# Four reorderings in a two-layer transformer kernel: W1 copy, second pair of tiles, last PSUM bank, threshold update

**Trace summary.** The page is one execution under the profiler, slowest core; times in us unless marked ns, Lnnn a source line. Parts: engine busy times, 40 slices in busy tenths (PEclk is TensorE's granted clock), DMA queues, the critical chain, the costliest instruction groups (busy, mean ns, idle before and its releaser), DMA issues.

```text
span 779.3 us, 19644 instructions
## 1 busy us (share of the span) xinstructions
PE 734.8 (94%) x6336; PEld 653.9 (84%) x6336; DVE 567.9 (73%) x1265; ACT 397.4 (51%) x873; POOL 453.8 (58%) x577
## 2 busy tenths in 40 slices
PE   6999999999999999999996999899989889999994
PEld 4888854989999999999986999777778678888983
DVE  5878863887787776777748778389899766677642
ACT  5445444444544444544533888546668564544411
POOL 3777767998867776985422223023367635666363
PEclk9999999999999999999998999989999999999998
DMA  9799653344444434433149886235447765666342
GB/s 252 218 267 276 195 131 95 89 137 128 114 118 121 122 103 128 132 112 96 62 138 277 266 278 218 58 69 115 107 98 177 214 229 132 146 145 148 58 52 30
DMA packets 151106, 113.99 MB, mean 146 GB/s; under 512 B 59360, under 2 KB 141283, under 8 KB 151013
## 3 DMA queue, kind: packets, MB, share of 16 engines
q1 hardware_dynamic: 137812, 86.94, 40.4%
q0 software_dynamic: 12624, 25.35, 13.1%
q10 hardware_dynamic: 576, 0.53, 0.4%
HBM read 68.68 MB, written 40.80 MB: 140 GB/s over the span
## 4 chain that ended last, share of the span: by engine, by line
PE 78%; DVE 12%; issue 4%; ACT 3%; POOL 1%; DVEq 1%; DMA 0%; POOLq 0%; ACTq 0%
PE bank L864 13%; PE bank L1134 11%; PE banks L882 10%; PE bank L935 6%; PE banks L1145 5%; PE banks L738 4%; PE banks L803 3%; PE bank L745 3%; PE banks L952 3%; PE banks L792 3%; DVE rw L1687 2%; PE bank L1041 2%; PE bank L1024 2%; PE bank L851 1%; DVE rt L1679 1%
## 5 line engine op out<-in xcount | busy, mean ns | idle before, releaser
L864 PE MATMUL bank<-rw,rt 128*128 128x128 f32 x1136 | 139.8, 276 | 4.9 <-DVE rt L1679 4.0
L864 PEld LDWEIGHTS bank<-rw,rt 128*128 128x128 f32 x1136 | 132.5, 192 | 8.1 <-DVE rt L1679 6.6
L882 PE MATMUL banks<-r_split,rt_split 128*128 x852 | 118.8, 289 | 0.1
L2131 POOL DMA_INDIRECT ults_by_choice_and_token<-rw,y_id x71 | 79.6, 1121 | 61.2 <-ACT rw L1297 54.3
L882 PEld LDWEIGHTS banks<-r_split,rt_split 128*128 128x128 f32 x852 | 106.1, 191 | 0.3 <-issue 0.3
L1290 ACT ACTIVATE rt_split<-rw 128x512 fp32r<-128x512 f32 x71 | 44.7, 630 | 102.3 <-DVE rw L1687 100.7
L1693 DVE TENSOR_TENSOR rt_split<-rw,rt_split 128x512 fp32r<-128x512 f32 x71 | 60.3, 849 | 48.7 <-ACT rt_split L1290 48.7
L1134 PE MATMUL bank<-r_split 128*128 128x512 f32 x384 | 89.6, 391 | 1.3 <-issue 1.1
L1687 DVE TENSOR_TENSOR rw<-rw 128x512 f32<-128x512 f32 x71 | 76.8, 1082 | 18.8 <-ACT rw L1284 18.3
L1134 PEld LDWEIGHTS bank<-r_split 128*128 128x128 f32 x384 | 71.5, 188 | 16.3 <-issue 1.9
L2230 POOL DMA_INDIRECT out_x<-r,idx x32 | 50.2, 1568 | 53.1 <-DVE r L1989 45.3
(11 more groups left out here) (253 smaller groups left out, 1569.7 us busy)
## 6 DMA issues: line engine op xcount, KB each, us to landing
rt<-in_w SPq DMA_DIRECT2D x24, 512.0 KB, 4.8
rw<-rows_by_expert SPq DMA_DIRECT2D x71, 128.0 KB
r<-in_w SPq DMA_DIRECT2D x16, 512.0 KB, 7.2
rt<-ults_by_choice_and_token SPq DMA_DIRECT2D x32, 256.0 KB, 3.6
rw<-in_x SPq DMA_DIRECT2D x16, 256.0 KB, 5.2
rw<-in_sin_q SPq DMA_DIRECT2D x32, 128.0 KB
rw<-x_layer SPq DMA_DIRECT2D x16, 256.0 KB
x_plus_bias<-rw SPq DMA_DIRECT2D x16, 256.0 KB, 2.9
```

Source lines behind the costliest of these rows:

```text
L864: last = pe.matmul(bank[1 + t % 2][:, k * P:(k + 1) * P], c_w1[:, t % 2, c, k * P:(k + 1) * P], c_xT[:, t % 2, c, :], start=c == 0, stop=c ...
L882: last = pe.matmul(bank[6 + t % 2][:, 0:D], h[:, t % XB, c, :], w[:, ds(e2, 1), o + c * D:o + (c + 1) * D], start=n == 0, stop=n == 3 * HC ...
L2131: pool.indirect_dma_start(y0_d[:, :], bass.IndirectOffsetOnAxis(y_id[:, t:t + 1].bitcast(I32), 0), c_y[:, t % XB, :], None, bounds_check=l ...
```

**Starting point.**

| what | value |
|---|---|
| time, median of 3 (lowest to highest) | 781.14 us (780.14 to 783.71) |
| profiled execution, its own time | 781.04 us |
| its span in the profile | 779.3 us |
| busy: TensorE matmul | 734.8 us (94%) |
| busy: VectorE | 567.9 us (73%) |
| busy: ScalarE | 397.4 us (51%) |
| busy: GpSimd | 453.8 us (58%) |
| chain that ended last, by engine | TensorE 78%, VectorE 12%, issue 4%, ScalarE 3% |
| expert steps, layer 0 | about 133 to 400 us |
| last attention tiles, start of the projections | about 400 to 426 us |
| block attention with the search | about 497 to 558 us |

**Task.**

```python
xn = layernorm(x)
x = x + L0_attn(xn) + L0_ffn(xn)     # attention without softmax, rotary, 16 heads; 8 experts, 2 per token:
                                     # y = square(relu(xn @ w1[e])) @ w2[e], weighted by softmax of the top 2
xn = layernorm(x)
x = x + L1_attn(xn) + L1_ffn(xn)
# L1_attn: 8 heads, blocks of 64: probs = softmax(q k^T / sqrt(32)); out = probs @ v; out @ Wo + bo
# L1_ffn: each of 8 experts takes its 512 tokens of highest score (4096 / 8); silu(x W1) * (x W3) @ W2
```

**Change tried.** VectorE's expert loop calls `copy_w1(t)` ahead of `low0(t - 2)`. The first transpose of the projections stands after the attention of tile 29 instead of after tile 31, and VectorE's sums and moments of the second pair stand between its last `add_attention` calls. The last unit's queries and keys go to banks 2 and 1 instead of 2 and 3, and TensorE waits for four copies fewer before the search. In each tile `judge` stands ahead of the reciprocal.

```diff
-            def queries_keys(v, halves=range(2)):
+            def queries_keys(v, halves=range(2), banks=(2, 3)):
...
-                                last = pe.matmul(bank[2 + b][:, j % 2 * D:(j % 2 + 1) * D], w[:, c, j * P:(j + 1) * P],
+                                last = pe.matmul(bank[banks[b]][:, j % 2 * D:(j % 2 + 1) * D], w[:, c, j * P:(j + 1) * P],
...
                 if i == NE:
                     bias_of_values()
-            transpose_unit(Unit(0, 0, 2))
+                elif i == NT - 3:
+                    transpose_unit(Unit(0, 0, 2))
...
             scores(Step(0, 0))
-            queries_keys(last_u, [1])
+            queries_keys(last_u, [1], (2, 1))
             arrive(pe)
-            pe.wait_ge(qk1_sb, 4 * NU)
+            pe.wait_ge(qk1_sb, 4 * NU - 4)
...
-            def keep_queries_keys(v):
+            def keep_queries_keys(v, banks=(2, 3)):
...
-            keep_queries_keys(last_u)
+            keep_queries_keys(last_u, (2, 1))
...
             for t in range(2, ST0 + 2):
-                low0(t - 2)
                 if t < ST0:
                     copy_w1(t)
+                low0(t - 2)
...
-                elif i == NE + 10:
-                    moments_unit(0)
-                elif i == NE + 11:
-                    scale_unit(0)
+                elif i in (NE + 10, NE + 13):
+                    moments_unit((i - NE) // 13)
+                elif i in (NE + 11, NE + 14):
+                    scale_unit((i - NE) // 14)
+                if i in (NE + 11, NE + 12):
+                    combine(1, i - NE - 11)
             for u in range(NU + 1):
-                if 1 <= u < NU:
+                if 2 <= u < NU:
                     combine(u, 0)
                     combine(u, 1)
                     moments_unit(u)
...
                     dve.tensor_reduce(e_mx.rearrange("p (g j) -> p g j", g=4), sv, AX, ALU.max).then_inc(mx_r, 1)
+                    if search:
+                        judge(2 * s.t)
                     if VS <= s.back(2).t < VP:
...
                         dve.reciprocal(e_rc[:, b.par, :].unsqueeze(2), e_av[:, b.par, :, DK:VC]).then_inc(rc_r, 1)
                     if search:
-                        judge(2 * s.t)
                         propose(2 * s.t + 1, 1)
```

More of the change, by code:

```diff
@@ L1335, in normal_unit @@
                                    bias=d_nm[:, v.k % 2, i:i + 1], scale=d_rs[:, v.k % 2, i:i + 1]).then_inc(xn_r, 1)
-            def keep_queries_keys(v):
+            def keep_queries_keys(v, banks=(2, 3)):
                 for j in range(2 * DC):
                     act.wait_ge(qk1_ps, 2 * v.u + j // 2 + 1)
-                    act.activation(qk_all[:, j, ds(2 * P * v.u, 2 * P)], bank[2 + j // 2][:, j % 2 * D:(j % 2 + 1) * D],
+                    act.activation(qk_all[:, j, ds(2 * P * v.u, 2 * P)], bank[banks[j // 2]][:, j % 2 * D:(j % 2 + 1) * D],
                                    ACT.Identity, bias=bqk1_s[:, j:j + 1]).then_inc(qk1_sb, 1)
```

**Predicted.** The prediction took TensorE to bound the kernel in all four places; 3.8 + 2.2 + 0.7 + 2.7 = 9.4 us off 781.1 gave 771.7, put at 772.0 us for losses at the joints, range 767.5 to 777.0.

**Outcome.** Faster: a run takes 1.7% less time than it did.

The changed kernel takes 767.87 us (median of 4, 767.73 to 768.04), the kernel before in the same comparison 781.52 us. The ratio is 0.9834, 95% interval 0.9818 to 0.985: faster by 1.7%, 13.65 us. The predicted time was 772.0 us; the time lies at the low end of the range.

A forecast was written before the change was run, and what follows sets the result against it.

The forecast's parts named there:

- The W1 copy: Expert loop: copied ahead of the low part, it runs in VectorE's idle time; 3.8 of TensorE's 4.0 us wait won.
- 0.7 us earlier in each step: Expert loop: the copy of W1, ahead of the low part's subtraction, runs in VectorE's idle time, 0.7 us earlier per step.
- The low part is needed only steps later: Expert loop: claim that the low part, now behind the copy of W1, is needed only steps later; no size of its own.
- The second pair: Start of the projections: TensorE waited 5.0 us for its normalised rows; second transpose at about 419.1 instead of 421.28, 2.2 us.
- The last bank: Search start: first count no longer waits 0.93 us for ScalarE's copies; 0.9 us earlier, table load hides some, 0.7 us.
- The threshold update (judge) ahead of the reciprocal: Search tiles: update ends before GpSimd starts, 0.42 us in 11 tiles; TensorE becomes the bound, so 0.25 us each, 2.7 us.
- The forecast slower case: Expert loop: copy meets GpSimd's products, about 2.4 instead of 0.8 us in ten steps; time near 786; slower given 0.03.
- Only the holes that TensorE waits in can be given back: All four places of the change: TensorE is nearly always busy, so only its program's waits can be won; no separate size.

**Why the prediction was right in direction and too small in size.**

The main cause of the measured 13.65 us is the copy of W1 put ahead of the low part, which fills time in which VectorE had stood idle in each of the 71 expert steps. Alone it took the kernel from 780.71 to 772.31 us, 8.4 us, of which the trace places 7.1 us in the expert steps; the rest came with a shorter stretch of low granted clock later on. With the copy in its new place but VectorE made to idle again, the kernel took 779.14 us and the steps gave back 5.7 of the 7.1 us. The measured time lies 0.4 us inside the forecast range, though the largest term of its sum was little more than half of what it measured.

- **The W1 copy, predicted 3.8 us, measured 7.1 us in the steps: the term that was mis-sized.** The mechanism was right. The size was taken from the six gaps of 4.0 us in which TensorE's matmuls stood idle before the W1 products. The weight loads of the same products had ten gaps of 6.6 us. A matmul's interval in this profile is modelled and overlaps its neighbours; four of the ten gaps left no idle time before a matmul, and the other six left 0.24 us less. Two more runs bear it out. With the copy ahead but the idle time put back, the steps took 5.7 us longer than with the copy ahead alone; the weight loads waited 4.7 us for the copy, the matmuls 2.3 us. With the low part put off by a step, the steps took 9.9 us longer than with the copy ahead alone; the second product's weight loads waited 9.2 us, its matmuls 6.7 us. The Trainium skill says of busy time, in "Perfetto Trace Analysis", section "Identifying the Most-Contended Engine", that matmul busy share is not a good measure of how close a kernel is to its roofline, because pipelined matmuls look smaller in the trace, and it names the busy share of weight loads (with the share of peak FLOPs) instead. The idle time measured here leans the same way.
- **Where the copy's gain lies.** The forecast spoke of 0.7 us earlier in each step. In the 36 steps from 179.8 to 313.9 us VectorE idled 24.4 us before the change and nothing was won there: these steps took 134.1 us with both kernels. All 7.1 us are in 19 steps before and behind them, and the weight loads' ten waits lie in these.
- **"The low part is needed only steps later".** That is more than the trace gives: the low part ended a median of 3.3 us before the second product's weight loads, about one step of TensorE (3.4 to 4.3 us), and as much after the change. It was enough for the move of one operation, but not for more. With the low part a full step later, and the copy in its old place, the weight loads of the second product waited 9.2 us for it and the kernel took 784.5 us, against 780.55 before.
- **The second pair, whose sums moved in between the last attention sums, predicted 2.2 us, measured 3.1 us in the trace and 2.3 us as the median of the part alone.** Two effects were missed that partly cancel. The shorter wait, 0.81 us instead of 4.95 us, kept the granted clock at 1.00, so 24 products took 3.08 us instead of 4.49 us: 1.4 us. The transpose came earlier than reckoned too; the first product gained 3.2 us. Against this, the next three pairs came 5.2 to 5.3 us apart instead of 4.71 us, which cost 1.5 us, 1.3 us of it seen as waits of the weight loads for rows and ScalarE's copies. In the trace VectorE starts the third pair's sums at 411.50 us, behind the first pair's low part (410.90 us); that this order is the cause was not tried.
- **The last bank, which frees the first count of the search from waiting for ScalarE's copies, predicted 0.7 us.** The first count gained 0.7 us on the products ahead of it, from 10.2 to 10.9 us. This part wasn't run alone, and in the profiled executions 0.3 us were lost again before tile 5. The stretch of low clock was 10.2 us long in both, but ended 13.9 us after the first count before and 14.8 us after it now; that this cost the 0.3 us is not shown.
- **The threshold update (judge) ahead of the reciprocal, predicted 2.7 us, measured 1.9 us in the search and 0.6 us behind it.** The collision was read rightly: the update fell from 0.64 to 0.22 us, since GpSimd's product now starts behind it. A limit by VectorE alone would have given 0.42 us a tile; it is 0.20 us, since VectorE now waits 0.36 us for the second count, as the prediction said it would and at 0.25 us had put slightly too high. The 0.6 us lie between the last count and the experts of layer 1, and the kernel with judge first alone has them too (67.2 us there against 67.8 us before); how they come about was not looked into.
- **The forecast slower case**, a copy that meets GpSimd's work more often, came in part: the copy's mean rose from 894 to 1048 ns, and seven copies took 2.3 to 2.8 us where two had taken over 2.4 us before. But they fell into time that the new order had freed, and no W1 product waited. By its own terms, ten steps of 1.5 us on 781.1 us less the other gains of 5.6 us, that case would have been 790.5 us and not 786.
- **"Only the holes that TensorE waits in can be given back".** Of the 13.0 us, 9.7 us are idle time of TensorE (44.5 us before, 34.8 us after) and 3.3 us are busy time (734.8 and 731.5 us). The 1.4 us of the 24 products at the higher clock are a part of it.

The sum was 9.4 us and the trace shows 13.0: 3.3 us more from the copy, 0.9 us more from the pair, 0.2 us less from judge, and 0.3 us lost early in the search; this adds up to 13.1 us with rounding. The three parts run alone add up to 8.4 + 2.3 + 2.3 = 13.0 us, and with the 0.7 us of the bank to 13.7 us. That this meets the measured 13.65 us so closely is partly chance, as the 8.4 us hold some 1.3 us that came with the clock; within that, the parts hardly help or hinder one another.

**What to carry to other kernels.**

Before sizing a wait of TensorE, add up the idle time of its weight loads as well as that of its matmuls; where they differed here, the weight loads' was the nearer one each time (6.6 against 4.0 us where 7.1 us were won). Idle time of another engine says where something can be moved to, not what it is worth: half of VectorE's 48.7 us was worth nothing. When an in-order engine waits for a short result of another in every step, put an operation with no such need into that gap, but move each one by no more than its consumer leaves. And keep register loads ahead of waits: in this kernel a wait placed ahead of one, instead of behind it, cost 36 us.

**What the runs showed of the hardware.**

**The clock after a hole.** A wait of TensorE of 4.95 us, behind four transposes, took the granted clock to 0.50 of full speed about 2 us after it began (at 418.4 us), and the clock was back at 1.00 only after 3.9 us of dense products (at 425.2 us), and after 4.7 us in the kernel with the W1 copy moved alone. A wait of 0.81 us left it at 1.00. The Trainium skill describes a gate between 1.2 and 2.4 GHz that closes after idleness and opens after sustained work, in "TensorE: Matmul & The Clock Gate", section "What's actually happening"; by that rule the trace agrees, with 0.50 and 1.00.

**The length of the slow stretch varies.** At the start of the search TensorE is little used for some 4 us, and the clock falls. In the profiled executions of the kernel before and after it then stayed at 0.50 for 10.2 us, and in those with the copy alone and with judge alone moved for 3.4 us, while TensorE was busy for most of that time. In stretches of 4 us from the first count on (start:end, length, TensorE busy, granted clock, DMA share, GB/s), after the change and with the copy alone:

```profile
489.20:493.20 4.00, 1.49 (x39) 1.00 0.41 98
493.20:497.20 4.00, 3.18 (x54) 0.57 0.22 33
497.20:501.20 4.00, 3.84 (x57) 0.50 0.18 29
501.20:505.20 4.00, 4.00 (x57) 0.65 0.27 41
```

```profile
493.50:497.50 4.00, 1.54 (x40) 1.00 0.55 115
497.50:501.50 4.00, 3.32 (x54) 0.57 0.13 21
501.50:505.50 4.00, 3.78 (x67) 1.00 0.30 45
```

Between the kernel before and the one with the copy alone, whose searches are the same code, it goes with about 2 us: 56.9 and 54.7 us from the first to the last count. The 38 executions of the kernel before point the same way: the 11 with a mean granted clock of 0.989 or more had a median of 779.4 us, the 8 with 0.985 or less one of 781.6 us. So a difference of 2 us between two of these kernels can be this and no more. The changed kernel did not show it: its four executions, with mean clocks of 0.989 to 0.993, lie within 0.3 us. What decides on the length was not tried.

**A register load that isn't hidden.** Two kernels differ only in the place of one wait in VectorE's copy of W1, ahead of its register load or behind it. VectorE's gap before the copy was 1.44 us with the wait ahead and 0.87 us with it behind, so the load cost about 0.57 us in a step; the kernel took 815.45 and 779.14 us, 36 us or 0.51 us a step.

**VectorE and GpSimd.** After the change copies of W1 took 0.68 us at best and 2.8 us at worst. The 29 copies with no product of GpSimd beside them took 0.68 to 0.86 us; each of the seven over 2.2 us lay over a row of GpSimd products without a gap, as the one at 345.30 us (2.45 us) over five products from 344.72 to 348.07 us. One-element updates of the threshold took 0.64 us instead of 0.22 us when GpSimd's product started with them. The Trainium skill, in "SBUF — State Buffer", section "SBUF: two separate sides", calls the port pair that both share an exclusive lock: a VectorE instruction with two inputs in SBUF and a GpSimd instruction that reads SBUF exclude one another, and the one that has it keeps it for its whole instruction. The update reads several inputs in SBUF, and its 0.64 us, which end at 521.19 us while GpSimd's 0.62 us end at 521.18 us, agree with that. Their starts are 0.01 us apart in the rows, too near to tell which came first.
